# A vision tower on one core: the second norm's statistics one step later in the first loop, and the attention's result first in VectorE's step

## The edit

All that depends on the second norm (index 1) moves one step later: its statistics from lag 2 to 3, the transposes and q, k, v from 3 to 4, the sums and products of the attention by one, its projection from 5 to 6, the pooling from 7 to 8. The attention's result on VectorE goes from lag 5 to 6 and from near the end of the step to its start. The sum with the stream, its statistics and what is kept of them go from lag 6 to 7. The order of the three norms' statistics on VectorE changes too. No operation is added or taken away for an image; `LAG1`, the number of steps behind the last image, stays 8 (it was one more than the largest lag used).

```diff
@@ SyncE @@
-                if on(9):
-                    copy_fresh(n - 9, 1 - p)
+                if on(10):
+                    copy_fresh(n - 10, p)
@@ GpSimd @@
-                if on(5):
-                    sum_products(n - 5)
-                    denominators(n - 5)
+                if on(6):
+                    sum_products(n - 6)
+                    denominators(n - 6)
@@ ScalarE @@
-                if on(4):
-                    copy_hnT(n - 4)
                 if on(5):
-                    attention_sums(n - 5, 1 - p)
+                    copy_hnT(n - 5)
+                if on(6):
+                    attention_sums(n - 6, p)
                 if p == 1 and on(3):
                     high_tab(i - 1)
-                if on(2) or on(7):
+                if on(2) or on(8):
                     sqrt_of_var(n - 1)
-                if on(5):
-                    attention_roots(n - 5)
-                if on(3):
-                    normalise_h1(n - 3, n - 1)
+                if on(6):
+                    attention_roots(n - 6)
+                if on(4):
+                    normalise_h1(n - 4, n - 1)
@@ VectorE @@
                 if on(6):
-                    add_attention(n - 6, p)
-                if on(2):
-                    collect(1, n - 2, stream(n - 2), h1_ready)
+                    attention_result(n - 6, p)
+                if on(7):
+                    add_attention(n - 7, 1 - p)
+                if on(7):
+                    collect(2, n - 7, summed(1 - p), resid_ready)
+                if on(3):
+                    collect(1, n - 3, stream(n - 3), h1_ready)
                 if on(1):
                     collect(0, n - 1, embedded(1 - p), embed_done)
-                if on(6):
-                    collect(2, n - 6, summed(p), resid_ready)
-                if on(1) or on(6):
-                    aggregate(n, [k for k, lag in ((1, 2), (0, 1), (2, 6)) if on(lag)], collected(n))
-                if on(7):
-                    keep_pooled(n - 7)
+                if on(1) or on(7):
+                    aggregate(n, [k for k, lag in ((2, 7), (1, 3), (0, 1)) if on(lag)], collected(n))
+                if on(8):
+                    keep_pooled(n - 8)
+                if on(5):
+                    attention_products(n - 5, 1 - p)
                 if on(4):
-                    attention_products(n - 4, p)
-                if on(3):
-                    low_hnT(n - 3)
-                if on(5):
-                    attention_result(n - 5, 1 - p)
+                    low_hnT(n - 4)
                 if p == 0 and on(2):
                     low_tab(i - 1)
-                if on(1) or on(6):
+                if on(1) or on(7):
                     invert(n)
                 if on(1):
                     normalise_embedded(n - 1, 1 - p, n)
-                if on(6):
-                    keep_ln(n - 6, n)
+                if on(7):
+                    keep_ln(n - 7, n)
@@ TensorE @@
-                if on(3):
-                    transpose_normalised(n - 3)
+                if on(4):
+                    transpose_normalised(n - 4)
                 if on(0):
                     embed(n, p, 0)
                 if p == 1 and on(0):
                     transpose_tab(i)
-                if on(7):
-                    pool_tokens(n - 7, 1 - p)
+                if on(8):
+                    pool_tokens(n - 8, p)
                 if on(0):
                     embed(n, p, 1)
-                if on(5):
-                    project(n - 5, 1 - p)
-                if on(3):
-                    qkv(n - 3)
+                if on(6):
+                    project(n - 6, p)
+                if on(4):
+                    qkv(n - 4)
```

More of the change, by code:

```diff
@@ L325, in vit_tower @@
         LAG1 = 8
-        LAST_LN = B + 5
         LAG2 = 4
@@ L436, in step1 @@
                     load_tab(i - 1)
-            over_images(sp, 2, 9, step1)
+            over_images(sp, 2, 10, step1)
             store_tab(B // 2 - 1)
@@ L521, in step1 @@
                     low_x(n, p)
-                if on(5):
-                    sum_products(n - 5)
-                    denominators(n - 5)
-            over_images(pool, 2, 5, step1, after={1: affine_weights})
+                if on(6):
+                    sum_products(n - 6)
+                    denominators(n - 6)
+            over_images(pool, 2, 6, step1, after={1: affine_weights})
             pool.memset(row[4], 1.0).then_inc(ones_set, 1)
@@ L785, in invert @@
                 dve.wait_ge(ln_sd, c)
-                at_least(dve, hn_ready, min(c - 2, B) if isinstance(c, int) else c - 2)
-                at_least(dve, ffn_ln_kept, c - 6)
+                at_least(dve, hn_ready, min(c - 3, B) if isinstance(c, int) else c - 3)
+                at_least(dve, ffn_ln_kept, c - 7)
                 nc.vector.reciprocal(ln[0:HALF, :, :, 0], sd[0:HALF, :, :]).then_inc(ln_rs, 1)
@@ L901, in collected @@
                 if not isinstance(c, int):
-                    return 6 * c - 12
-                return 2 * (min(c, B) + min(max(c - 1, 0), B) + min(max(c - 5, 0), B))
+                    return 6 * c - 16
+                return 2 * (min(c, B) + min(max(c - 2, 0), B) + min(max(c - 6, 0), B))
             def step1(n, p, i, on):
                 if on(6):
-                    add_attention(n - 6, p)
-                if on(2):
-                    collect(1, n - 2, stream(n - 2), h1_ready)
+                    attention_result(n - 6, p)
[5 more added lines that the diff above has]
+                    collect(1, n - 3, stream(n - 3), h1_ready)
                 if on(1):
                     collect(0, n - 1, embedded(1 - p), embed_done)
-                if on(6):
-                    collect(2, n - 6, summed(p), resid_ready)
-                if on(1) or on(6):
-                    aggregate(n, [k for k, lag in ((1, 2), (0, 1), (2, 6)) if on(lag)], collected(n))
-                if on(7):
-                    keep_pooled(n - 7)
-                if on(4):
-                    attention_products(n - 4, p)
-                if on(3):
-                    low_hnT(n - 3)
-                if on(5):
-                    attention_result(n - 5, 1 - p)
+                if on(1) or on(7):
[4 more added lines that the diff above has]
+                    attention_products(n - 5, 1 - p)
+                if on(4):
+                    low_hnT(n - 4)
                 if p == 0 and on(2):
                     low_tab(i - 1)
-                if on(1) or on(6):
+                if on(1) or on(7):
                     invert(n)
```

## What the kernel has to compute

```python
h = layernorm(patches(x) @ w_tok + b_tok) * gamma + beta
# attention with one dimension per head-channel pair, cut to what is computed:
n = layernorm(h)
q, k, v = split(n @ w_qkv);  q, k = q / norm(q), k / norm(k)      # norms over the tokens
y = v * k * k * q / (196 + sum(q) * sum(k))                       # up to sums over tokens
h = h + y @ w_attn + b_attn
# a feed-forward part with a router: of 3072 features the 768 best are kept for each image
n = layernorm(h)
keep = top768(relu(mean_tokens(n) @ w1.T) @ w2.T)
out = h + relu((n @ w_mfc.T)[:, keep]) @ w_ffn[:, keep].T
```

## Where the time went without the edit

| | |
|---|---|
| median of 3 runs | 1345.3 us (1343.45 to 1345.41) |
| the profiled execution, its time | 1345.11 us |
| the profiled execution, its span | 1343.3 us |
| PE, DVE, ACT, POOL busy, of the span | 85%, 70%, 57%, 58% |
| mean granted TensorE clock | 0.928 |
| PE, DVE, ACT, POOL busy in 200 to 300 us | 94.97, 66.14, 68.55, 62.46 us |

### Profiler output for the unedited kernel

How to read it: one execution, slowest core, us unless ns; L and a number is a source line. 1 busy time by engine, 2 the same in 40 slices (tenths; PEclk the granted TensorE clock), 3 DMA queues, 4 the chain that set the end, 5 groups by cost and what they waited for, 6 DMA issues and landing times.

```text
span 1343.3 us, 40527 instructions
## 1 busy us (share of the span) xinstructions
PE 1143.6 (85%) x13284; PEld 1066.0 (79%) x13284; DVE 937.3 (70%) x3132; ACT 765.8 (57%) x2272; POOL 783.8 (58%) x886
## 2 busy tenths in 40 slices
PE   2689999999999999999761114999999999999998
PEld 2688888888888888888651113999999999999998
DVE  3356666666666676666638887888778877887784
ACT  2466666666676766666422421555556555655564
POOL 3556656565666656566200004777777777777774
PEclk9789999999999999999855555999999999999999
DMA  8657566666656666663000002555555555555554
GB/s 174 140 137 168 143 162 156 150 159 147 165 140 166 147 157 152 155 158 98 26 19 0 0 0 74 169 167 166 168 171 168 164 167 171 169 166 167 171 169 114
DMA packets 159224, 183.44 MB, mean 137 GB/s; under 512 B 28522, under 2 KB 140660, under 8 KB 159188
## 3 DMA queue, kind: packets, MB, share of 16 engines
q1 hardware_dynamic: 134612, 107.46, 33.4%
q0 software_dynamic: 24576, 75.52, 19.3%
HBM read 158.93 MB, written 14.35 MB: 129 GB/s over the span
## 4 chain that ended last, share of the span: by engine, by line
PE 36%; issue 20%; POOL 16%; DVE 14%; DMA 8%; SPq 3%; ACT 1%; DVEq 1%; POOLq 0%; ACTq 0%
POOL arena L542 15%; DMA arena<-ffn_table,index 7%; PE ps L1244 4%; PE ps L1256 4%; PE ps L1245 3%; PE ps L1187 3%; PE ps L1189 3%; PE ps L1188 3%; PE ps L1207 3%; DVE arena L974 2%; PE ps L1210 2%; PE ps L1208 2%; PE ps L1209 2%; DVE yT_b L830 2%; PE ps L1212 2%
## 5 line engine op out<-in xcount | busy, mean ns | idle before, releaser
L542 POOL DMA_INDIRECT arena<-ffn_table,index x384 | 389.9, 1015 | 249.4 <-DVE index L1107 142.1
L1187 PE MATMUL ps<-wtok_h,work 128*98 128x192 f16 x1024 | 258.9, 253 | 28.2 <-POOL work L495 18.7
L1189 PE MATMUL ps<-wtok_h,work 128*98 128x192 f16 x1024 | 256.2, 250 | 0.0
L1188 PE MATMUL ps<-wtok_l,work 128*98 128x192 f16 x1024 | 256.2, 250 | 0.0
L495 POOL TENSOR_TENSOR work<-arena,work 128x1568 f16<-128x1568 f32 x64 | 203.5, 3180 | 35.7 <-ACT work L577 35.7
L726 ACT ACTIVATE work<-ps 128x392 f16<-128x392 f32 x192 | 95.4, 497 | 198.8 <-PE ps L1213 126.1
L1408 PE MATMUL ps<-arena,work 128*98 128x192 f16 x768 | 189.9, 247 | 2.2 <-DVE work L1129 1.3
L1410 PE MATMUL ps<-arena,work 128*98 128x192 f16 x768 | 189.0, 246 | 0.0
L1409 PE MATMUL ps<-arena,work 128*98 128x192 f16 x768 | 189.0, 246 | 0.0
L718 ACT ACTIVATE work<-ps 128x768 f16<-128x768 f16 x192 | 148.6, 809 | 13.2 <-PE ps L1381 9.0
L1187 PEld LDWEIGHTS ps<-wtok_h,work 128*98 128x98 f16 x1024 | 130.4, 127 | 29.6 <-issue 18.7
(11 more groups left out here) (222 smaller groups left out, 3578.6 us busy)
## 6 DMA issues: line engine op xcount, KB each, us to landing
arena<-in_x_dram SPq DMA_DIRECT2D x384, 196.0 KB, 3.7
resid<-fresh SPq DMA_DIRECT2D x64, 147.0 KB
out_dram<-fresh SPq DMA_DIRECT2D x64, 147.0 KB
arena<-ffn_table,index POOLq DMA_INDIRECT x384
ffn_table<-tab_rows SPq DMA_DIRECT2D x32, 144.0 KB, 3.6
wm_in<-in_L_ffn_w_mfc_dram SPq DMA_DIRECT2D x32, 72.0 KB, 3.0
wf_a<-in_L_ffn_w_proj_dram SPq DMA_DIRECT2D x32, 48.0 KB, 2.7
wf_b<-in_L_ffn_w_proj_dram SPq DMA_DIRECT2D x32, 24.0 KB, 2.5
```

Source lines behind the costliest of these rows:

```text
L542: pool.indirect_dma_start(gathered[g][:, s, :], None, table, bass.IndirectOffsetOnAxis(index[g % 2][:, s:s + 1], 0)).then_inc(rows_in[g], 16)
L1187: nc.tensor.matmul(o, x_h[0:KX, p, j // 2, half, j % 2], wtok_h[0:KX, j, :], start=(j == 0), stop=False)
L1188: nc.tensor.matmul(o, x_h[0:KX, p, j // 2, half, j % 2], wtok_l[0:KX, j, :], start=False, stop=False)
L1189: last = nc.tensor.matmul(o, x_l[0:KX, p, j // 2, half, j % 2], wtok_h[0:KX, j, :], start=False, stop=(j == JH - 1))
```

## A guess before measuring

TensorE was taken to bound the first loop, waiting only for the attention's result; the second loop stays the same. 1345.3 - 35 + 10 = 1320 us; the forecast given was 1321 us, range 1311 to 1335.

## Timing with the edit

Run time went down by 2.4%.

The kernel takes 1312.63 us (median of 4 runs, 1311.02 to 1314.75) against 1344.78 us before: a ratio of 0.9762, 95% interval 0.9747 to 0.9776, or 32 us less. The page of the kernel after has these lines: the span, TensorE's busy time, and in 40 slices TensorE's busy tenths and its granted clock.

What follows compares the result with a forecast made beforehand.

Steps and rivals of the forecast that it cites:

- the wait that it named: First loop, 150 to 550 us: TensorE waits only for the attention's result, 0.5 to 0.7 us a step; it goes entirely.
- 35 us of saving: First loop: about 58 steps with all stages busy, each 0.6 us shorter, save 35 us.
- 10 us of cost for a longer pipeline: Ends of the first loop: one more step costs 7 us in the drain and 3 us in the thinner filling.
- VectorE's wait for GpSimd's h1: VectorE, statistics of h1: a step later, they no longer wait for GpSimd, but that is off the path; no size given.
- VectorE's step, opening with the result, finds the denominator ready: VectorE's step start: denominator ready at 306.37, step begins 308.07, result about 1 us later, TensorE asks some 6 us after.
- The slower way that was named: VectorE's opening waits for the denominator because ScalarE's roots slip; old wait stays, longer pipeline is paid: 1355 us; slower 0.09.

## Review

### Why the prediction was right, and where its terms were off

The prediction, 1321 us in a range of 1311 to 1335, held 1312.63 us, near its lower end. Its mechanism was right: the wait that it named went, for the reason that it gave. Its sum was not. It put 35 us of saving against 10 us of cost for a longer pipeline; the trace has 25.4 us of saving in the full steps, and 6.8 us of saving, not 10 us of cost, in the filling and the drain together. The two errors have opposite signs, and that they partly cancel is luck: with its own 35 us and the ends as measured, the sum would have been 1303.5 us, below the range.

The main cause of the gain is the place of the attention's result in VectorE's order. Before, VectorE did it behind the pooled copies, which wait for TensorE's pooling in the middle of each step, and TensorE then stood idle for 0.5 us a step (20.7 us in 41 steps) before it could project the result. With this one call moved to the start of VectorE's step, and nothing else changed, the kernel took 1306.71 us against 1343.31 us of the kernel before, measured beside it, and that wait was gone. With the statistics moved one step later but the result left near the end of the step, it took 1355.05 us and TensorE waited 21.1 us in 42 steps as before.

Point by point:

- That VectorE's wait for GpSimd's h1, which the later statistics remove, is off the path: right. VectorE waited 64 us in 41 steps for h1. Without that wait but with the late result the kernel was slower; with 63.0 us of it kept and the result ahead of the pooled copies it was faster still, 1301.15 us. Taken away alone, it only moved to the next wait: VectorE then waited 93.4 us instead of 40.6 at the pooled copies.
- That VectorE's step, opening with the result, finds the denominator ready, and TensorE asks for the result some 6 us later: right. In one step after the change the denominator ended at 303.84 us, VectorE opened the step at 305.55, the result was there at 307.20 and was taken at 313.53. The result took 1.65 us from the opening instead of about 1 us, and the slack hid it.
- The saving of 35 us, from 58 full steps with 0.6 us each: over-sized. From the 8th to the 64th image 56 steps saved 25.4 us, 0.45 a step. Two steps now take 18.45 us as a rule instead of 19.50, 0.53 a step. A part of the rest went to a wait that had been hidden before, the load of the feed-forward table's rows, at which TensorE now waits 4.4 us in 43 steps, 0.1 us a step; about as much went at two spots, up to 148 and up to 353 us, where two steps took 21.6 and 20.6 us.
- The longer pipeline as +7 us in the drain and +3 us in the filling: this is the step that failed. The drain became 3.7 us shorter (51.84 to 48.14 us) and the filling 3.1 us. The sum charged for the extra step and forgot that the wait that the change removes stands in the steps of the drain too, and weighs more there: with no embedding to fill the time, TensorE waited up to 3.5 us for one result. The experiments separate the two. With the result first and no step added, the drain was 43.12 us, 8.7 us shorter than before at nearly the same granted clock (0.66 and 0.63): this is the saving that the sum left out. With the step added as well, the drain was 48.14 us, 5.0 us more. The 5.0 us are not the step's price alone, since that drain ran at a higher granted clock, 0.78. Where the result stays late, the added step cost 11.2 us of drain (63.02 us, clock 0.64). In the filling no cost of the step shows: 108.58 us with it and 108.46 us without. Why both are some 3 us shorter than before stays open; TensorE's wait for the result was only 1.0 us of the old filling.
- The slower way that was named, 1355 us, with the old wait kept because the step's opening waits for its denominator: it did not come about, for the denominator was ready. Its price fits another case: the kernel with the statistics later and the result left late, which keeps the old wait and pays for the longer pipeline, measured 1355.05 us.

So the statistics' move, which the change makes together with the other, was not needed, and the change is some 5.9 us slower with it than with the result's move alone (1312.63 against 1306.71 us). These two were measured at different times, each beside the kernel before, and the intervals of their ratios (0.9747 to 0.9776 and 0.9696 to 0.976) just touch, so the size is uncertain. By the marks of the two traces 5.0 us more lie in the drain and 1.55 us more up to the last image's embedding, while the part behind the maximum is 1.4 us shorter.

### What to carry to other kernels

When a saturated engine waits for a result, look first at the place of that result in the producer's own order: if its inputs are ready earlier than a wait that stands ahead of it, moving the one call above that wait may give the whole gain, with no longer pipeline. A wait of the producer that is followed by another wait may be free: here its removal moved idle time to the second wait and gained nothing. Where a change adds a pipeline step, count what it removes in the drain too: a wait of half a microsecond in the full steps was up to 3.5 us in this drain, where nothing covered it. And before two drains are compared, look at the granted clock of each.

### What the hardware showed that was not expected

The first of the two products of the result, 0.42 us in every step before, took 1.01 to 1.21 us in nearly all steps once it opened VectorE's step. It then runs beside GpSimd's products of the first norm; the same timeline has them:

```profile
305.64 1.00 POOL L484 TENSOR_TENSOR z<-z,gam 98x384 f32<-98x384 f32 x1 [1.81 <-DVE z L799]
306.84 1.22 POOL L487 TENSOR_TENSOR resid<-z,bet 98x384 f32 x1 [0.19 <-POOL z L484]
```

GpSimd's product ran to 306.64; the product on VectorE, begun at 305.84, ended at 306.86, 0.22 us after it. This distance is constant: in all 59 steps of this trace in which VectorE's product took over 0.5 us, it ended 0.21 to 0.23 us after the GpSimd operation beside it, whether it took 1.02 or 1.21 us. With the result moved only ahead of the pooled copies, the product ran beside the end of another GpSimd operation, of 3.19 us, and took about 0.65 us; there too it ended 0.21 to 0.23 us after it, in 58 steps. GpSimd's next sum, begun at 306.84 beside VectorE's second product (306.79 to 307.20), took 1.22 us instead of 1.00. In the last steps, with no such GpSimd operation beside it, VectorE's product took 0.42 us again. The page "SBUF — State Buffer" of the Trainium skill, section "Who interferes with whom", says that a VectorE instruction with two inputs in SBUF contends with a GpSimd instruction that reads SBUF, and that such contention is an exclusive lock, where the order of issue decides who is blocked. The constant 0.21 to 0.23 us between the ends agrees with it. TensorE did not wait for the result in the full steps all the same; whether the longer product has a part in the 5.6 us by which the place ahead of the pooled copies is faster was not tested.

The second thing is TensorE's clock. Twice between 100 and 600 us after the change, the granted clock fell within a loop that is otherwise at full speed: to 0.66 in 135 to 140 us, right after a wait of 1.73 us for the table's load, and to 0.66 in 340 to 345 us. Busy time around the second fall (PE, PEld, DVE, ACT, POOL, then the granted clock):

```profile
335.00:340.00 5.00, 4.23 (x45) 3.68 (x42) 2.93 (x14) 3.93 (x20) 4.62 (x4) 1.00 0.65 162
340.00:345.00 5.00, 5.00 (x36) 4.88 (x36) 4.04 (x14) 2.53 (x6) 2.01 (x5) 0.66 0.84 193
```

TensorE's timeline in the first of these stretches, and, for comparison, where the kernel with only the result moved to the step's start waited longest for the same load between 100 and 600 us:

```profile
339.00 0.31 PE L1264 MATMUL ps<-ident,wf_a 128*96 128x128 f32 x1 [0.77 <-DMA wf_b<-in_L_ffn_w_proj_dram]
...
133.48 0.31 PE L1265 MATMUL ps<-ident,wf_a 128*96 128x128 f32 x1 [0.99 <-DMA wf_b<-in_L_ffn_w_proj_dram]
```

After the change TensorE waited 0.77 us for the table's load, was busy again, and then ran partly at the lower level of 1.2 GHz, with matmuls of 0.37 us from 341.09 on that take 0.25 us otherwise. The two spots with longer steps, up to 148 and up to 353 us, hold the two falls. Before, a wait of 0.5 us in every step brought no such fall between 100 and 600 us. Nor did the 0.99 us of the other kernel: its granted clock stayed at 1.00 there. So the length of the one wait does not decide by itself, and what brought the falls about stays open.
